# Half of the second head's probabilities are transposed by transfers, and transposed data is stored without gaps

### What is the reference?

```python
def _L0_gnn_ref(x, w_qkv, w_proj, b_proj, ln_gamma, ln_beta, attn_mask):
    qkv = (x @ w_qkv).reshape(b, n, 3, H, hd).transpose(2, 0, 3, 1, 4)
    q, k, v = (qkv[0], qkv[1], qkv[2])
    attn = jnp.einsum('bhnd,bhmd->bhnm', q, k) * scale
    attn = jnp.where(attn_mask[None, None] == 0, -jnp.inf, attn)
    attn = jax.nn.softmax(attn, axis=-1)
    o = jnp.einsum('bhnm,bhmd->bhnd', attn, v).transpose(0, 2, 1, 3).reshape(b, n, d)
    o = o @ w_proj + b_proj
    mu = jnp.mean(o, axis=-1, keepdims=True)
    var = jnp.mean(jnp.square(o - mu), axis=-1, keepdims=True)
    ln = (o - mu) * jax.lax.rsqrt(var + LN_EPS) * ln_gamma + ln_beta
    return o + ln
...
h = jnp.maximum(_layernorm(x, axis=-1), 0.0)
x = x + _L0_gnn_ref(h, L0_gnn_w_qkv, L0_gnn_w_proj, L0_gnn_b_proj, L0_gnn_ln_gamma, L0_gnn_ln_beta, adj)
```

### What was edited?

TensorE transposes four of the second head's eight tiles in each slot. The other four are split before they are transposed: ScalarE writes their high half in float16 (`high_part`), VectorE the low half (`low_part`), and one more transfer a slot transposes both halves (`turn_part`). In PSUM one bank then holds a slot's four tiles, and the banks alternate by slots, so that `copy_transposed` and `low_transposed` are one instruction of 128x512 a slot each, not two. The layouts of `pt`, `p_half` and `ht` are turned so that each transposing transfer writes one unbroken run in every partition; the matmuls read their moving operands from there in runs of 128 elements.

```diff
@@ -19,6 +19,8 @@
 RING = 4
 BLOCK = 32
 
+TURNED = 4
+
 F32 = mybir.dt.float32
 F16 = mybir.dt.float16
 BF16 = mybir.dt.bfloat16
@@ -125,8 +127,8 @@
         gamma_b = sb("gamma_b", [P, D], F32)
         beta_b = sb("beta_b", [P, D], F32)
         ident = sb("ident", [P, P], F32)
-        ht = sb("ht", [P, 2, KT, N], F16)
-        ht_hi, ht_lo = ht[:, 0], ht[:, 1]
+
+        ht = sb("ht", [P, TILES, 2, KT, P], F16)
@@ -137,9 +139,10 @@
 
         v = sb("v", [P, 2, 2, TILES, 2 * P], F16)
         probs_even = sb("probs_even", [P, 2, N], F32)
-        pt = sb("pt", [P, 2, 2, 2, TILES, 2 * P], F16)
-
-        p_half = sb("p_half", [P, 2, 2, N], F16)
+        pt = sb("pt", [P, 2, 2, 2, TILES, 2, P], F16)
+
+        p_half = sb("p_half", [P, 2, TILES, 2, P], F16)
+        p_part = sb("p_part", [P, 2, TURNED, 2, P], F16)
         ot_hi = sb("ot_hi", [P, PAIRS, N], F16)
         ot_lo = sb("ot_lo", [P, PAIRS, N], F16)
         xt = sb("xt", [P, RING, D], F32)
...
@@ -343,8 +349,7 @@
                 sp.wait_ge(done["v"], count(("v", 1, 3), b - 1))
                 sp.wait_ge(done["qk"], count(("qk", PAIRS - 1, 1 if t < TILES // 2 else 3), b - 1))
                 sp.wait_ge(h_split, (b - 1) * TILES + t + 1)
-                rows = slice(t * P, (t + 1) * P)
-                sp.dma_start(ht[:].rearrange("p e k n -> p (e k) n")[:, :, rows], h_rows[t],
+                sp.dma_start(ht[:, t].rearrange("p e k n -> p (e k) n"), h_rows[t],
                              transpose=True).then_inc(h_turned[t], 16)
 
             def turn_probs(g):
@@ -354,8 +359,15 @@
                 if n < 2:
                     sp.wait_ge(mask_ready, TILES // 2 * (n + 1))
                 since(sp, heads_ready, n - 1)
-                sp.dma_start(pt[:, n % 2, 0].rearrange("p e t n -> p (e t) n")[:, :, a * P:(a + 1) * P],
-                             p_half[:, a].rearrange("p e n -> p (e n)"), transpose=True).then_inc(p_turned[a], 16)
+                sp.dma_start(pt[:, n % 2, 0, a].rearrange("p t e n -> p (t e) n"),
+                             p_half[:, a].rearrange("p t e n -> p (t e n)"), transpose=True).then_inc(p_turned[a], 16)
+
+            def turn_part(g):
+
+                n, a = g // 2, g % 2
+                sp.wait_ge(part_split, g + 1)
+                sp.dma_start(pt[:, n % 2, 1, a, 0:TURNED].rearrange("p t e n -> p (t e) n"),
+                             p_part[:, a].rearrange("p t e n -> p (t e n)"), transpose=True).then_inc(part_turned[a], 16)
 
             def send_sums(n):
@@ -385,6 +397,7 @@
                         spread_sums(n)
                     if g:
                         turn_probs(g - 1)
+                        turn_part(g - 1)
                     if s in TURN_AT and not last:
                         for t in TURN_AT[s]:
                             turn_rows(b + 1, t)
...
@@ -449,30 +463,31 @@
             def transposes(g):
 
                 pe.wait_ge(exp_ready, 2 * g + 2)
-                for half in range(2):
-                    since(pe, pt_ready, 2 * g - 1 + half)
-                    for i in range(4):
-                        t = half * 4 + i
-                        last = nc.tensor.transpose(ps_t[:, half, i, :], probs[g % 2][:, 1, t * P:(t + 1) * P], ident[:])
-                    last.then_inc(transposed, 1)
+                since(pe, pt_ready, g - 1)
+                for i in range(TILES - TURNED):
+                    t = TURNED + i
+                    last = nc.tensor.transpose(ps_t[:, g % 2, i, :], probs[g % 2][:, 1, t * P:(t + 1) * P], ident[:])
+                last.then_inc(transposed, 1)
 
             def values(b, w, c, part):
                 n = (b * PAIRS + w) * CHUNKS + c
                 if part == 0:
-                    pe.wait_ge(pt_ready, 4 * (n + 1))
+                    pe.wait_ge(pt_ready, 2 * (n + 1))
                     for a in range(2):
                         pe.wait_ge(p_turned[a], 16 * (n + 1))
+                        pe.wait_ge(part_turned[a], 16 * (n + 1))
                     since(pe, o_scaled, n)
                     if n == 0:
                         pe.wait_ge(w_max_ready, 2)
                 if c == 0 and w % 2 == 0:
                     pe.wait_ge(read["v"], (b * 2 + w // 2) * 4 + 2 * part + 2)
+                to = ps_o[:].rearrange("p (a n) -> p a n", a=2)
                 for t in range(4 * part, 4 * part + 4):
                     for ve, pe_ in ((1, 0), (0, 1), (0, 0)):
                         for h in range(2):
                             col = (w % 2) * P + h * HD
-                            last = nc.tensor.matmul(ps_o[h * HD:(h + 1) * HD, :], v[:, w // 2, ve, t, col:col + HD],
-                                                    pt[:, c % 2, h, pe_, t, :], start=(t == 0 and ve == 1),
+                            last = nc.tensor.matmul(to[h * HD:(h + 1) * HD], v[:, w // 2, ve, t, col:col + HD],
+                                                    pt[:, c % 2, h, :, t, pe_, :], start=(t == 0 and ve == 1),
                                                     stop=(t == TILES - 1 and ve == pe_))
                 if part == 1:
                     last.then_inc(heads_ready, 1)
...
@@ -517,16 +532,15 @@
                 elif kind == "qk":
                     _, pair, i = unit
                     col = (0 if i % 2 else D) + pair * P
-                    rows = slice(i // 2 * HALF, (i // 2 + 1) * HALF)
-                    last = split_matmuls(bank, lambda k, e: w_[e][:, k, col:col + P],
-                                         lambda k, e: h_[e][:, k, rows], tiles)
+                    rows = slice(i // 2 * TILES // 2, (i // 2 + 1) * TILES // 2)
+                    last = split_matmuls(bank.rearrange("p (t n) -> p t n", n=P), lambda k, e: w_[e][:, k, col:col + P],
+                                         lambda k, e: ht[:, rows, e, k, :], tiles)
                 else:
                     _, half, i = unit
                     col = 2 * D + half * 2 * P
                     for e2 in range(2 * part // parts, 2 * (part + 1) // parts):
-                        rows = slice((2 * i + e2) * P, (2 * i + e2 + 1) * P)
                         last = split_matmuls(bank[:, e2 * 2 * P:(e2 + 1) * 2 * P],
-                                             lambda k, e: h_[e][:, k, rows],
+                                             lambda k, e: ht[:, 2 * i + e2, e, k, :],
                                              lambda k, e: w_[e][:, k, col:col + 2 * P], range(KT))
                 if part == parts - 1:
                     last.then_inc(done[kind], 1)
@@ -600,14 +614,19 @@
                 since(dve, inv_out, 16 * (n - 1))
                 nc.vector.transpose(inv_turned[:, n % 2, :], inv_sum[:, n % 2, :]).then_inc(inv_in_rows, 1)
 
+            def low_part(g):
+                dve.wait_ge(part_high, g + 1)
+                nc.vector.scalar_tensor_tensor(
+                    out=p_part[:, g % 2, :, 1, :], in0=probs[g % 2][:, 1, 0:TURNED * P].rearrange("p (t n) -> p t n", n=P),
+                    scalar=P_SCALE, in1=p_part[:, g % 2, :, 0, :], op0=ALU.mult,
+                    op1=ALU.subtract).then_inc(part_split, 1)
+
             def low_transposed(g):
-                c, col = g // 2 % 2, g % 2 * P
-                for half in range(2):
-                    tiles = slice(half * 4, half * 4 + 4)
-                    dve.wait_ge(pt_high, 2 * g + half + 1)
-                    nc.vector.scalar_tensor_tensor(
-                        out=pt[:, c, 1, 1, tiles, col:col + P], in0=ps_t[:, half, :, :], scalar=P_SCALE,
-                        in1=pt[:, c, 1, 0, tiles, col:col + P], op0=ALU.mult, op1=ALU.subtract).then_inc(pt_ready, 1)
+                c, a = g // 2 % 2, g % 2
+                dve.wait_ge(pt_high, g + 1)
+                nc.vector.scalar_tensor_tensor(
+                    out=pt[:, c, 1, a, TURNED:TILES, 1, :], in0=ps_t[:, a], scalar=P_SCALE,
+                    in1=pt[:, c, 1, a, TURNED:TILES, 0, :], op0=ALU.mult, op1=ALU.subtract).then_inc(pt_ready, 1)
 
             def mask_and_max(g, h, j, first_window):
                 if first_window and h == 0:
...
@@ -720,6 +738,7 @@
                     mask_and_max(g, 0, s % TILES, first and s < TILES)
                     mask_and_max(g, 1, s % TILES, first and s < TILES)
                     if g:
+                        low_part(g - 1)
                         low_transposed(g - 1)
                     if two_ago:
                         standardise(b + two_ago[1], two_ago[0])
...
@@ -848,15 +867,14 @@
                 nc.scalar.activation(to[:, pair % 2, rows], bank, ACT.Copy, scale=OUT_OF_PSUM).then_inc(high["qk"], 1)
 
             def copy_transposed(g):
-                n, col = g // 2, g % 2 * P
+                n, a = g // 2, g % 2
                 if g % 2 == 0:
                     since(act, heads_ready, n - 1)
                 if n < 2:
                     act.wait_ge(mask_ready, TILES // 2 * (n + 1))
-                for half in range(2):
```

(40 more changed lines are left out.)

### What did one profiled run look like?

How to read it: one execution, slowest core, us unless ns; L and a number is a source line. 1 busy time by engine, 2 the same in 40 slices (tenths; PEclk the granted TensorE clock), 3 DMA queues, 4 the chain that set the end, 5 groups by cost and what they waited for, 6 DMA issues and landing times. The chain is left out here.

```text
span 3400.0 us, 83228 instructions
## 1 busy us (share of the span) xinstructions
PE 3326.3 (98%) x30242; PEld 2071.7 (61%) x30242; DVE 2778.1 (82%) x5033; ACT 2759.1 (81%) x4998; POOL 2284.3 (67%) x2296
## 2 busy tenths in 40 slices
PE   6999999999999999999999999999999999999996
PEld 3565666656666565666656666566665656656564
DVE  6778888787887878878788887878878788787877
ACT  5887878879788887878878788787887878788784
POOL 6448667585775857758586675866758577585764
PEclk9999999999999999999999999999999999999999
DMA  5566666766667766677766667666576665766654
GB/s 177 101 130 146 125 138 126 133 147 130 139 120 133 150 130 143 116 134 149 130 146 120 133 136 134 142 134 137 120 133 150 135 142 113 133 149 131 146 106 92
DMA packets 1324677, 452.93 MB, mean 133 GB/s; under 512 B 1239920, under 2 KB 1272688, under 8 KB 1324272
## 3 DMA queue, kind: packets, MB, share of 16 engines
q1 hardware_dynamic: 1324272, 447.62, 65.0%
HBM read 109.84 MB, written 37.75 MB: 43 GB/s over the span
## 5 line engine op out<-in xcount | busy, mean ns | idle before, releaser
L617 DVE CUSTOM_DVE_ANT_0 ps_s<-ps_s,mask,score_scale 128x1024 f32<-128x1024 f32 x1024 | 1278.1, 1290 | 316.0 <-PE ps_s L445 311.8
L1009 POOL TENSOR_TENSOR p_half<-probs_even,p_half 128x1024 f16<-128x1024 f32 x256 | 546.1, 2133 | 526.6 <-ACT p_half L870 526.5
L858 ACT ACTIVATE pt<-ps_t 128x512 f16<-128x512 f32 x1024 | 555.6, 594 | 386.1 <-PE ps_t L456 381.8
L1009 POOL TENSOR_TENSOR p_half<-w_stage,p_half 128x1024 f16<-128x1024 f32 x256 | 547.9, 2140 | 469.1 <-ACT p_half L870 414.0
L474 PE MATMUL ps_o<-pt,v 128*64 128x256 f16 x12288 | 768.3, 275 | 3.4 <-DVE v L657 2.0
L474 PEld LDWEIGHTS ps_o<-pt,v 128*64 128x64 f16 x12288 | 631.2, 110 | 191.0 <-issue 122.3
L608 DVE SCALAR_TENSOR_TENSOR pt<-ps_t,pt 128x512 f16<-128x512 f32 x1024 | 656.8, 683 | 0.5 <-ACT pt L858 0.5
L492 PE MATMUL ps_f<-ht,w_hi 128*128 128x512 f16 x2024 | 643.4, 379 | 2.8 <-DVE q_lo L650 2.5
L445 PE MATMUL ps_s<-k_hi,q_lo 64*128 64x512 f16 x2048 | 395.1, 382 | 32.2 <-ACT probs_even L886 17.6
L445 PE MATMUL ps_s<-k_hi,q_hi 64*128 64x512 f16 x2048 | 390.1, 377 | 0.0
L445 PE MATMUL ps_s<-k_lo,q_hi 64*128 64x512 f16 x2048 | 389.9, 377 | 0.0
(11 more groups left out here) (124 smaller groups left out, 5532.9 us busy)
## 6 DMA issues: line engine op xcount, KB each, us to landing
w_stage<-in_x SPq DMA_DIRECT2D x128, 256.0 KB, 3.5
inv_b<-inv_rows SPq DMA_DIRECT2D x512, 64.0 KB, 2.7
xt<-in_x SPq DMA_DIRECT2D x124, 256.0 KB, 3.4
out<-xt SPq DMA_DIRECT2D x120, 256.0 KB, 3.2
pt<-p_half SPq DMA_TRANSPOSE x512, 4.3
pt<-in_adj SPq DMA_DIRECT2D x2, 2048.0 KB, 18.2
inv_rows<-inv_turned SPq DMA_DIRECT2D x256, 16.0 KB
w_stage<-in_L_gnn_w_qkv SPq DMA_DIRECT2D x4, 768.0 KB, 8.5
```

Of the source, the lines that this page charges most:

```text
L617: nc.vector.tensor_tensor_reduce(ps_s[:, h, :], ps_s[:, h, :], mask[:, j, :], score_scale[:], HUGE, ALU.add, ALU.min, neg_max[:, h:h + 1]) ...
L858: nc.scalar.activation(pt[:, n % 2, 1, 0, half * 4:half * 4 + 4, col:col + P], ps_t[:, half, :, :], ACT.Copy, scale=P_SCALE).then_inc(pt_h ...
L1009: nc.gpsimd.tensor_tensor(p_half[:, g % 2, 1, :], probs[g % 2][:, 0, :], p_half[:, g % 2, 0, :], ALU.subtract).then_inc(p_split, 1)
```

### How fast was the old version?

| | before |
|---|---|
| time, median of 3 | 3401.12 us (3397.89 to 3402.59) |
| profiled execution, its own time | 3402.1 us |
| span in the profile | 3400.0 us |
| PE busy | 3326.3 us (98%) |
| DVE busy | 2778.1 us (82%) |
| ACT busy | 2759.1 us (81%) |
| POOL busy | 2284.3 us (67%) |
| share of the DMA engines' time, main queue | 65.0% |
| DMA traffic | 452.93 MB in 1324677 packets |

### What was expected?

TensorE was taken to bound the kernel, busy 998.55 of 1000 us. From 3401 us, 213 us of transposes came off and 70 us were given back: 3258 us, range 3185 to 3345.

### Did it help?

Slower: a run takes 2.0% more time than it did.

The changed kernel takes 3467.74 us (median of four, 3465.05 to 3471.11), beside 3401.71 us before: 1.0197 times the time, 95% interval 1.0184 to 1.0209. It is 66 us slower. The profiled execution took 3471.11 us, its span is 3469.0 us.

The account below looks back on a forecast made before the run.

Parts of the forecast that it names:

- 213 us of transposes: TensorE, every slot: four of eight transposes taken out save about 0.42 us, 213 us over 512 slots, leaving 3188 us.
- 70 us given back: Slots with layer norm and projection work: VectorE or ScalarE needs 0.3 us over 6.03 in some 45%, about 70 us.
- VectorE's new instruction takes 683 to 1063 ns: VectorE, each slot: the new instruction reads SBUF and should take 683 to 1063 ns, judged by its neighbours.
- Writes without gaps: Transfers: half more probabilities' traffic on a DMA share of 0.68, partly offset by gapless writes; near full, not over.
- The strongest way to a slower time: Added transfer lands after the values need it; TensorE waits some 0.6 us a slot, about 3495 us; slower 0.10.

### Why was the prediction wrong?

The forecast was 3258 us, from 3401 us less 213 us of transposes plus 70 us given back; the kernel takes 3467.74 us. The main cause of the outcome is that 280 us were given back and not 70, by two causes that both sit in some of the 32 slots of a batch (a slot is one tile of 128 query rows for one pair of heads): VectorE held up by GpSimd in slots 0 to 13, where the output projection and its layer norm run (about 160 us), and the issue and load of transposing transfers in slots 21 to 31 (about 101 us). Without the second the kernel is faster than before: with plain copies of the same bytes, which leave the transposition out, it took 3366.5 us. With VectorE's new operand read from PSUM and two GpSimd steps cut to one column as well, it took 3207.0 us; the step from the one to the other is the 160 us, and it also took away GpSimd work that the kernel before had. Without the first cause alone the kernel would be faster than before too, by an estimate of 3467.7 - 160 = 3308 us that wasn't run.

- *Four transposes a slot are worth 0.42 us, 213 us in all, and would leave 3188 us: right.* The transposes take 0.42 us a slot where they took 0.86, slots without one of the two causes last 6.04 us where 6.03 was forecast, and the kernel with plain copies, the low half from PSUM and a relieved GpSimd took 3207.0 us.
- *VectorE's new instruction takes 683 to 1063 ns: right on the mean (967 ns) and useless as a mean.* It takes 0.69 us when GpSimd is quiet and up to 2.60 us beside it, most of all in slot 6 (2.10 us on the mean), one of the fullest. Reading the same operand shape from PSUM made it 676 to 692 ns and saved 56.6 us. The sign was there: the 1063 ns of the forecast's upper bound are the mean of a norm instruction that took 533 to 1491 ns in the kernel before, and 765 on the mean once GpSimd was relieved.
- *In some 45% of the slots VectorE or ScalarE needs 0.3 us more than 6.03, 70 us given back: this step failed, in size and in the engine.* The share was right: slots 0 to 13 are 44% of the slots. But they take 96.2 us a batch where 84.4 were hoped for, 0.84 us a slot and not 0.3, 189 us over 16 batches. ScalarE shows in slot 19 alone (6.51 us, scores that wait for exponentials). The engine that was left out of the sum is GpSimd: busy 67% on the mean, but 77.2 of the 90.7 us of these slots before (batch 8). Its large steps delay two small ones of the layer norm that VectorE needs, and they stretch VectorE's instructions that run beside them; a VectorE that is late reads its projection unit out of PSUM late, for which TensorE waits. With plain copies, taking VectorE's new instruction away altogether left 3319.2 us; cutting two GpSimd steps to one column took the kernel with the low half from PSUM from 3309.9 to 3207.0 us, in which VectorE's norm instruction waited 61 us less and took 51 us less. How much each of these two is worth wasn't parted.
- *Writes without gaps offset a part of the traffic, so the DMA engines come near full but not over: this step failed as well.* The share rose from 65.0 to 88.4% on the mean, near full as forecast, but to 1.02 in slots 21 to 31, where the transposes of normalised rows come on top. No offset shows: the packets stayed at 256 B, 1864944 in the queue after 1324272, 1056 more a slot, of which the added transfer is 1024; and one of 256 B took 23.9 ns on the mean after 23.3, by the packets' records in the two traces. Plain copies of the same bytes in the same packets took 3366.5 us, 101 us less. The layouts by themselves weren't run.
- *The strongest way to a slower time, the added transfer landing late, 0.6 us a slot and 3495 us: right in kind, and about a third of the answer (101 of 280 us).* It lands late not in each slot but mostly in slots 23, 25, 27 and 29, where TensorE waits for it 1.08, 2.73, 0.74 and 0.21 us on the mean, 91 us in all and not 307. That 3495 us lies near the 3467.7 measured is luck: the rest came from GpSimd. It lands late for the most part because its issue stands behind others: cut into two or three transfers each, plain copies lost 65.6 of those 101 us again.

The clock took its share, as a consequence. The trace has TensorE's granted clock at the lower of its two levels, 1.2 GHz, for 129.8 us of the changed kernel and for 25.2 us of the kernel before; 22 of the 33 falls come in slots 12, 13 and 25, in or just behind the longest waits. Half of the 104.6 us between them, 52 us, is about what that cost in TensorE's time, by an estimate from these two numbers; it is contained in the lengths of the slots above. TensorE's busy time fell by 148.5 us instead of 213 for the most part for this reason.

Open: why slots 0 to 13 take 92.7 us a batch without VectorE's new instruction, more than the 90.9 us before. Where the time goes can be read: VectorE's norm instruction waited 103.3 us for GpSimd in the whole run and took 153.6 us itself, 19.1 and 129.5 before. Why GpSimd's steps come later beside it, with no more work in these slots (77.6 us in batch 8, 77.2 before), wasn't taken apart. Open also is how the last 35.6 us of the transposition's cost divide between landing and issue.

### What carries over to other kernels?

When one engine at 98% is relieved, read the room of every other engine in each stage, not over the span: here VectorE and GpSimd had 81.5 and 77.2 us in a stage that was to shrink from 90.9 to 84.4 us, and small steps in line behind large ones, which had been nearly in time (9.8 us of waiting in all), became the wait. An operation that moves from PSUM to SBUF operands is not the same cost where GpSimd works on SBUF: 0.69 us became up to 2.60. Look at the spread of a duration, not its mean, before it is used as a bound. Work that is handed to transfers enters one ordered queue; count issue time in the stage where the queue is fullest, and how long after its data are ready the transfer is issued (4.6 us here, in slot 25).

### What did the runs show of the hardware?

A transposing SBUF-to-SBUF transfer costs its queue more than a plain copy of the same bytes in the same packets: 512 KB took a median of 2.1 us to issue and 256 KB 1.4 us, a plain copy of either 0.64 us; the main queue's share of the DMA engines was 88.4 and 72.3% in the two kernels. The Trainium skill, Advanced Engine Details and Errata, section "X-Bar Transpose (TRN2)", has transposing transfers as fast as regular ones; here the measurement differs, and decides.

The issue of a plain copy isn't a constant either: with twice as many packets for the same bytes the second copy of a slot took a median of 3.4 us in place of 0.64.

The stretch beside GpSimd goes both ways: with VectorE's new instruction reading two SBUF operands, GpSimd's busy time was 2384.0 us in the kernel with plain copies, with one of them in PSUM 2282.3 us. A VectorE instruction with one large SBUF operand is stretched too: the norm instruction, 128x512 in float32, took 2.32 us beside a GpSimd step of 2.13 us in one run, and 0.53 at the least.
